# Attention: projection and routing rows in two parts, and a causal mask in fewer matmuls

## Chip, cores and metric

One core of one Trainium2 chip. The metric is the device time of one execution in microseconds (us); lower is better.

## The reference

Two transformer layers in fp32 on 16 batches of 256 tokens, width 128. Layer 0 is attention with small heads and a mixture of experts. Layer 1, whose attention the change touches, is:

```python
x = x + attn0(layernorm(x));  x = x + moe0(layernorm(x))
# layer 1: causal attention, 16 heads of 64, width 128
qkv = layernorm(x) @ W_qkv + b_qkv
scores = Q @ K.T / sqrt(64) + triu(full(-10000.0), k=1)
x = x + (softmax(scores) @ V) @ W_out + b_out
# layer 1: top-2 of 8 experts
logits = layernorm(x) @ router_w.T
x = x + sum of the two best experts' outputs, weighted by softmax of their logits
```

## The kernel before

The program runs three stages: the first layer, causal attention together with the routing of tokens to experts (`stage_causal_attention` and `Route`), and the mixture of layer 1. The change is in the second, from about 460 to 1261 us.

A batch is two tiles of 128 tokens; its 16 heads are eight pairs u = 0 to 7. Each engine has its own instruction list, written by hand as a function `step(b, ...)` for b = -1 to 15, and semaphores tie them. One step does three things, spread over the pairs: attention of batch b (`live`), the q, k and v of batch b + 1 (`prepare`), and the routing of batch b - 1 (`routed`, from b = 1 on).

- TensorE, per pair u: `near_scores` of the next batch's pair u - 1 (L1112, rough scores for the row maxima), then `half_array_scores` (L1138, three products for each of two heads and two key tiles on half of the array each, and L1141, which subtracts the maxima through a selecting matrix `sel`), `full_array_mask` (L1148, four products of an identity with `mask_k`), `make_qk` of the next batch (L1096 to L1098, two times three products), `weigh_v` of pair u - 1 (L1159, L1162) and `make_v` (L1103 to L1105). Routing adds `turn_rows` at u = 2, `make_logits` at 3, `count` at 7. After the pairs: `near_scores` and `weigh_v` of pair 7, `project` of seven of eight head groups (L1171), `turn_max` (L1123), `turn_x` (L1078), then `project` of the eighth.
- ScalarE, per pair: the exponential (L996), `qk_hi` and `qk_full` for q and for k (L1003, L1007), the copy of v (L1010). `make_v` waits for the first `qk_full`, `near_scores` for the second `qk_hi`. Routing: roots at u = 0, `normal_rows` (L782, both tiles) at u = 1, `copy_rows` at 2. After the pairs: the copies of the turned maxima and of x (L1021, L1024).
- VectorE, per pair: `row_max` of the next batch's pair u - 1 (L928), `divide` of pair u - 1 (L937, L939); in between the routing: `statistics` at u = 0, `scales` at 1, `take_logits` and `choose` at 4, `choose_more` at 5. At u = 4 also `normalised` for the batch after the next. At the end `take_ranks`, the maxima and the division of pair 7, `weigh`, `positions`, and `residual` (L946), which adds the projection to x. The next step begins with `low_x` (L917), for which `make_qk` of pair 0 waits.
- GpSimd, per pair: `add_halves` (L1044) for `weigh_v`, and `low_qk` (L1037). At the end of a step, behind `positions`, four indirect DMAs scatter the rows of batch b - 1 (L846). They stand in GpSimd's list ahead of the next step's pair 0.

The projection's output `y_ps` shares a PSUM bank with v's, and the routing's `route_ps` one with k's. SyncE and its DMA queue have no part in this stage.

Of the kernel before, what the change touches and what calls it, by code (L numbers as in the profile page):

```python
# [23 lines left out]
P = 128  # L24
# [605 lines left out]
class Route:  # L630
# [146 lines left out]
    def normal_rows(self, act, r, j):  # L777
        nc, s = self.nc, self.s
        act.wait_ge(s["scale_ready"], r + 1)
        act.wait_ge(s["dest_ready"], r + 1)  # L780
        for t in range(TT):
            last = nc.scalar.activation(self.rows[j][:, t, :, 0:P],  # L782
                                        self.x[:, bass.ds(r * TT + t, 1), :].broadcast_to([P, 2, P]),
                                        ACT.Identity, scale=self.scale[:, t:t + 1], bias=self.shift[:, t:t + 1])
        last.then_inc(s["rows_ready"], 1)
# [13 lines left out]
    def turn_rows(self, pe, r, j, psum, ident):  # L799
        nc, s = self.nc, self.s  # L800
        pe.wait_ge(s["rows_ready"], r + 1)
# [49 lines left out]
def stage_causal_attention(nc, x, mean, rstd, w, ident, ident_r, route, normalisation):  # L851

    with ExitStack() as ctx:
# [15 lines left out]
        sel = sb("sel", [P, PAIRS, P], F32R)  # L869
        masked, held = sb("masked", [P, 2, TT, T]), sb("held", [P, 1])  # L870
        mask_k = sb("mask_k", [P, TT, T], F32R)
# [9 lines left out]
        y_ps, v_ps, maxT_ps, xT_ps = misc[0][:, 1, :], misc[0][:, 1, :], misc[1][:, 0, :], near[:, 0, 0, :]  # L881
# [8 lines left out]
        with nc.Block() as block:  # L890
# [7 lines left out]
            def _(dve):  # L898
                values_bias = probs[:, 0].rearrange("p a b -> p (a b)").rearrange("p (f c) -> p f c", f=NF1)
                nc.vector.tensor_copy(values_bias, w["bv"][:].unsqueeze(2).broadcast_to([P, NF1, P])).then_inc(s["const_done"], 1)  # L900
                nc.vector.tensor_copy(sel[:], w["sel"][:].unsqueeze(2).broadcast_to([P, PAIRS, P])).then_inc(s["const_done"], 1)
                nc.vector.tensor_copy(mask_k[:], w["mask_k"][:]).then_inc(s["const_done"], 1)
                nc.vector.memset(ones[:], 1.0).then_inc(s["const_done"], 1)
                nc.vector.memset(neg_max[:], 0.0).then_inc(s["const_done"], 1)
                route.constants_of()
                dve.wait_ge(s["const_done"], 5)
# [42 lines left out]
                def step(b, i, live, prepare, more, routed, first=False, half=0):  # L949
                    if prepare:  # L950
                        low_x(b + 1, 1 - i)
                    for u in range(PAIRS):
                        if routed and u == 0:
                            route.statistics(dve, b - 1, s["x_done"])
                        if routed and u == 4:
# [7 lines left out]
                        if routed and u == 4:  # L963
                            route.choose(dve, b - 1)
                        if routed and u == 5:
# [12 lines left out]
                    if live:  # L978
# [10 lines left out]
            def _(act):  # L989
                def step(b, i, live, prepare, more, routed, first=False, half=0):  # L990
                    for u in range(PAIRS):
# [21 lines left out]
                        if routed and u == 1:  # L1013
                            route.normal_rows(act, b - 1, 1 - i)
                        if routed and u == 2:
# [16 lines left out]
            def _(pool):  # L1032
# [32 lines left out]
                pool.wait_ge(s["const_done"], 6)  # L1065
# [3 lines left out]
            def _(pe):  # L1069
# [11 lines left out]
                def make_qk(nb, u, j, live, routed):  # L1081
                    for c in range(2):
                        if u and c:
                            pe.wait_ge(s["qk_full_ready"], 2 * (NF1 * nb + u))
                            if routed and u == 3:
                                pe.wait_ge(route.s["rowsT_ready"], nb - 1)
                            if routed and u == 4:
# [3 lines left out]
                        elif c == 0:  # L1091
                            pe.wait_ge(s["x_ready"], nb + 1)
                            if live:
                                pe.wait_ge(s["x_done"], nb - 1)
# [513 lines left out]
```

## Time and profile before

| | |
|---|---|
| median of three runs | 1495.85 us (1490.91 to 1498.09) |
| profiled execution, its own time | 1498.24 us |
| its span, first to last instruction | 1496.4 us |
| busy share of the span | PE 82%, VectorE 64%, ScalarE 49%, GpSimd 47% |
| mean granted clock of TensorE | 0.917 |

PE is TensorE's matmul, PEld its weight load, DVE VectorE, ACT ScalarE, POOL GpSimd. In the rows in order of time, columns are start (us from the span's start), duration (us), engine, line of the kernel, operation, output <- inputs, shapes and count of merged instructions; in brackets the idle time of the engine just before and what ended it. A row can merge several instructions of one line, so its duration is from the first one's start to the last one's end, and neighbours overlap. The granted clock is a share of 2.4 GHz; 0.50 is 1.2 GHz.

### The profile page before, as it was taken

To read this page: it belongs to the slowest core of one execution; us is meant where nothing else is said; L and a number is where in the kernel's file an instruction comes from. 1 tells how busy PE (TensorE), PEld (TensorE's weight loads), DVE (VectorE), ACT (ScalarE), POOL (GpSimd) and SP (SyncE) were. 2 spreads that over 40 slices of the span, in tenths; PEclk is the share of its full clock that TensorE was granted. 3 is DMA by queue.
4 is the path that set the end of the run, shared out by engine and by line. 5 is a ranking of instruction groups with operands and counts; after the bars stand their busy time and mean duration, and the time that the engine had idled before them with its cause. 6 is when DMAs were issued, how large, how long until landed. Compare 5 with 4: busy or idle time off the path is not lost. (4 is left out here: it accounts for less than half of the span.)

```text
span 1496.4 us, 26958 instructions
## 1 busy us (share of the span) xinstructions
PE 1223.7 (82%) x9830; PEld 1005.2 (67%) x9830; DVE 961.7 (64%) x2724; ACT 727.4 (49%) x1534; POOL 696.7 (47%) x665
## 2 busy tenths in 40 slices
PE   0436999999945899999999999999999996399990
PEld 0115888789844777777777777777777774298980
DVE  1699988898245477766787678667776775422115
ACT  0224666666643554554455445554555532344440
POOL 0564455454003445555556554555555543255552
PEclk9857999999975799999999999999999999599996
DMA  9730000000000000000000000000000000355546
GB/s 323 310 149 1 0 0 0 0 0 1 2 1 0 1 2 7 3 8 9 8 2 9 8 9 2 9 8 8 7 4 8 9 8 8 104 197 189 200 156 184
DMA packets 48803, 73.07 MB, mean 49 GB/s; under 512 B 7197, under 2 KB 35952, under 8 KB 48048
## 3 DMA queue, kind: packets, MB, share of 16 engines
q1 hardware_dynamic: 43696, 61.28, 11.7%
q0 software_dynamic: 4992, 10.27, 1.9%
q8 instruction: 70, 1.15, 0.3%
q14 instruction: 45, 0.37, 0.1%
HBM read 22.36 MB, written 29.53 MB: 35 GB/s over the span
## 5 line engine op out<-in xcount | busy, mean ns | idle before, releaser
L937 DVE RECIPROCAL cau_recip<-cau_pv 128x256 f32<-128x256 f32 x128 | 224.8, 1756 | 157.4 <-PE cau_pv L1162 155.7
L1044 POOL TENSOR_TENSOR cau_both<-cau_probs 128x512 f32<-128x512 f32 x128 | 164.1, 1282 | 257.3 <-ACT cau_probs L996 257.0
L996 ACT ACTIVATE cau_probs<-cau_scores 128x1024 f32<-128x1024 f32 x128 | 130.7, 1021 | 206.5 <-PE cau_scores L1148 206.5
L928 DVE CUSTOM_DVE_ANT_0 cau_masked<-cau_near,all_w_c_mask_q 128x256 f32<-128x256 f32 x512 | 186.3, 420 | 68.2 <-issue 67.0
L1037 POOL TENSOR_TENSOR cau_qk_lo<-cau_qk_full,cau_qk_hi 128x256 fp32r<-128x256 f32 x256 | 182.4, 732 | 26.0 <-ACT cau_qk_full L1007 25.9
L551 PE MATMUL lat_mixed_ps<-w_b_w,lat_h 128*128 128x128 f32 x1024 | 139.3, 279 | 17.1 <-ACT lat_h L450 16.1
L1159 PE MATMUL cau_pv<-cau_probs,cau_v 128*64 128x256 f32 x1024 | 140.9, 397 | 2.9 <-POOL cau_both L1044 2.9
L551 PEld LDWEIGHTS lat_mixed_ps<-w_b_w,lat_h 128*128 128x128 f32 x1024 | 124.6, 191 | 25.7 <-ACT lat_h L450 25.7
L1385 POOL DMA_INDIRECT expert_rows<-top_y,top_dest x92 | 88.1, 957 | 92.5 <-DVE top_y L1317 71.1
L450 ACT ACTIVATE lat_h<-lat_h_ps,w_b_b 128x256 f32<-128x256 f32 x256 | 104.7, 475 | 46.5 <-PE lat_h_ps L543 45.2
L1003 ACT ACTIVATE cau_qk_hi<-cau_misc,all_w_c_bqk 128x256 fp32r<-128x256 f32 x256 | 121.6, 475 | 10.1 <-PE cau_misc L1098 10.1
L1007 ACT ACTIVATE cau_qk_full<-cau_misc,all_w_c_bqk 128x256 f32<-128x256 f32 x256 | 123.7, 483 | 0.0
L215 POOL TENSOR_TENSOR lat_weighted<-lat_scores,lat_v 128x2048 f32<-128x2048 f32 x16 | 72.3, 4518 | 86.2 <-ACT lat_scores L509 42.6
L221 POOL TENSOR_TENSOR lat_products<-lat_qk 128x2048 f32<-128x2048 f32 x16 | 74.7, 4670 | 74.3 <-DVE lat_weighted L215 56.8
L1148 PE MATMUL cau_scores<-cau_mask_k,all_ident_r 128*128 128x128 f32 (+1 forms) x512 | 98.0, 316 | 0.0
L1159 PEld LDWEIGHTS cau_pv<-cau_probs,cau_v 128*64 128x64 f32 x1024 | 62.9, 138 | 39.7 <-POOL cau_both L1044 3.1
L1317 DVE TENSOR_TENSOR top_y<-top_y_ps,top_wb 128x512 f32<-128x512 f32 x23 | 15.9, 691 | 113.3 <-PE top_y_ps L1422 113.3
L1112 PE MATMUL cau_near<-cau_qk_hi 64*128 64x256 f32 x512 | 66.5, 338 | 25.9 <-ACT cau_qk_hi L1003 23.5
L1422 PEld LDWEIGHTS top_y_ps<-top_wb,top_h 128*128 128x128 f32 x736 | 85.6, 192 | 1.9
L1422 PE MATMUL top_y_ps<-top_wb,top_h 128*128 128x128 f32 x736 | 85.7, 275 | 0.0
L1148 PEld LDWEIGHTS cau_scores<-cau_mask_k,all_ident_r 128*128 128x128 f32 x512 | 71.1, 201 | 18.2 <-issue 2.7
L541 PE MATMUL lat_h_ps<-lat_x_hi,lat_w_hi 128*128 128x256 f32 x256 | 83.3, 325 | 0.0
(283 smaller groups left out, 3207.8 us busy)
## 6 DMA issues: line engine op xcount, KB each, us to landing
token_rows<-blank SPq DMA_DIRECT2D x26, 645.0 KB, 10.7
top_wa<-top_w SPq DMA_DIRECT2D x23, 512.0 KB, 4.0
top_wb<-all_w_d_wb SPq DMA_DIRECT2D x23, 322.0 KB, 2.5
top_rows<-token_rows SPq DMA_DIRECT2D x23, 258.0 KB, 3.1
top_back<-expert_rows SPq DMA_DIRECT2D x16, 256.0 KB, 4.5
all_w_d_wb<-in_d_wb SPq DMA_DIRECT2D x1, 2576.0 KB, 15.2
all_x<-in_x SPq DMA_DIRECT2D x4, 512.0 KB, 6.1
w_b_w<-in_b_w SPq DMA_DIRECT2D x2, 1024.0 KB
```

The costliest lines, as they stand in the source:

```text
L450: last = nc.scalar.activation(h[:, e % 2, f, :], h_ps[:, e % 2, f, :], ACT.Gelu, bias=wf["b1"][:, at:at + 1])
L551: last = mm(mixed_ps[:, tile(t)], h[:, e % 2, f, tile(t)], wf["w2"][:, e * FT + f, :], start=False, stop=(e == E - 1 and f == FT - 1), ski ...
L928: last = nc.vector.tensor_tensor_reduce(out=masked[:, i, qt, :], in0=near[:, i, qt, :], in1=w["mask_q"][:, qt, :], scale=-1.0, scalar=3.0e ...
L937: nc.vector.reciprocal(recip[:], pv[u % 2][:, 1, :]).then_inc(s["recip_ready"], 1)
L996: nc.scalar.activation(probs[:, u % 2], scores[:], ACT.Exp, scale=DH1 ** -0.5)\
L1003: nc.scalar.activation(qk_hi[:, f, :], misc[c][:, 0, :], ACT.Identity, bias=w["bqk"][:, f:f + 1]).then_inc(s["qk_hi_ready"], 1)
L1007: nc.scalar.activation(qk_full[:, c, :], misc[c][:, 0, :], ACT.Identity, bias=w["bqk"][:, f:f + 1]).then_inc(s["qk_full_ready"], 1)
L1037: nc.gpsimd.tensor_tensor(qk_lo[:, f, :], qk_full[:, c, :], qk_hi[:, f, :].bitcast(F32), ALU.subtract).then_inc(s["qk_lo_ready"], 1)
L1044: nc.gpsimd.tensor_tensor(both[:, u % 2], probs[:, u % 2, :, 0:T], probs[:, u % 2, :, T:2 * T], ALU.add)\
L1148: last = mm(scores[:, i, kt * T:kt * T + n], ident_r[:], mask_k[:, kt, 0:n], start=False, stop=(kt == TT - 1), skip_group_check=True)
L1159: mm(pv[u % 2][rows(i), 0, :], v[i_v][:, kt, h * DH1:(h + 1) * DH1], probs[:, u % 2, i, kt * T:(kt + 1) * T], start=(kt == 0), stop=False, ...
L1422: last = mm(y_ps[:, k % 2, t, :], h[:, k % 2, f, t * P:(t + 1) * P], wb[k % 3][:, 0, f * D:(f + 1) * D], start=(f == 0), stop=(f == FT - 1))
```

## The change

- *Projection in two parts.* Of the eight head groups, four (`HELD` = 4) are projected at the end of the step and the other four in the next step, behind `make_qk` of pair 0. `y_ps` moves into the bank of `pv[0]`, so the first part waits until pair 6 is divided, and the next batch's `weigh_v` of pair 0 waits until the residual is added. VectorE's `residual` moves from the end of the step to pair 0 of the next, behind `low_x` and ahead of `statistics`.
- *Routing rows in two parts.* `normal_rows` does one tile at u = 1 and one at u = 2. What follows moves on by one pair: `turn_rows` and `copy_rows` to 3, `make_logits` to 4, `take_logits` and `choose` to 5, `choose_more` to 6.
- *Mask.* Of the four 128 x 128 blocks of a head, the one that is masked throughout (second key tile, first query tile) is added with the maxima: `neg_max` gets one more column that holds the constant, and `sel` gets a second half that picks it for the second key tile. The two triangles on the diagonal are added by one product of 256 columns, whose output is two blocks of the head's scores. `full_array_mask` has two products for a pair of heads and not four.
- *The wait for the turned maxima* stands behind the first tile's scores and no longer ahead of them.

```diff
-        for t in range(TT):
-            last = nc.scalar.activation(self.rows[j][:, t, :, 0:P],
...
-        last.then_inc(s["rows_ready"], 1)
+        for t in tiles:
+            nc.scalar.activation(self.rows[j][:, t, :, 0:P],
...
+                .then_inc(s["rows_ready"], 1)
...
-        pe.wait_ge(s["rows_ready"], r + 1)
+        pe.wait_ge(s["rows_ready"], TT * (r + 1))
...
-        sel = sb("sel", [P, PAIRS, P], F32R)
+        sel = sb("sel", [P, TT, PAIRS, P], F32R)
-        mask_k = sb("mask_k", [P, TT, T], F32R)
+        mask_k = sb("mask_k", [P, TT, P], F32R)
-        y_ps, v_ps, maxT_ps, xT_ps = misc[0][:, 1, :], misc[0][:, 1, :], misc[1][:, 0, :], near[:, 0, 0, :]
+        y_ps, v_ps, maxT_ps, xT_ps = pv[0][:, 0, :], misc[0][:, 1, :], misc[1][:, 0, :], near[:, 0, 0, :]
+        HELD = NF1 // 2
...
-                nc.vector.tensor_copy(sel[:], w["sel"][:].unsqueeze(2).broadcast_to([P, PAIRS, P])).then_inc(s["const_done"], 1)
+                for kt in range(TT):
+                    last = nc.vector.tensor_copy(sel[:, kt], w["sel"][:, kt, :].unsqueeze(2).broadcast_to([P, PAIRS, P]))
+                last.then_inc(s["const_done"], 1)
...
+                dve.wait_ge(s["const_done"], 5)
+                nc.vector.tensor_copy(neg_max[:, :, :, PAIRS], w["later"][:]).then_inc(s["const_done"], 1)
...
                         if routed and u == 0:
+                            residual(b - 1)
                             route.statistics(dve, b - 1, s["x_done"])
-                        if routed and u == 4:
+                        if routed and u == 5:
                             route.take_logits(dve, b - 1, route_ps)
...
-                        if routed and u == 4:
+                        if routed and u == 5:
                             route.choose(dve, b - 1)
-                        if routed and u == 5:
+                        if routed and u == 6:
                             route.choose_more(dve, b - 1)
...
-                    if live:
+                    if live and not prepare:
                         residual(b)
...
-                        if routed and u == 1:
-                            route.normal_rows(act, b - 1, 1 - i)
-                        if routed and u == 2:
+                        if routed and u in (1, 2):
+                            route.normal_rows(act, b - 1, 1 - i, [u - 1])
+                        if routed and u == 3:
                             route.copy_rows(act, b - 1, route_ps)
...
                             pe.wait_ge(s["x_ready"], nb + 1)
-                            if live:
-                                pe.wait_ge(s["x_done"], nb - 1)
...
-                        pe.wait_ge(s["maxT_ready"], b + 1)
...
+                        if u == 0 and kt == 0:
+                            pe.wait_ge(s["maxT_ready"], b + 1)
                         for i in range(2):
-                            mm(to[i], sel[rows(i), u, :], neg_maxT[rows(i), :], start=False, stop=False,
+                            mm(to[i], sel[rows(i), kt, u, :], neg_maxT[rows(i), :], start=False, stop=False,
                                skip_group_check=True)
...
-                    for kt in range(TT):
-                        for i in range(2):
-                            n = (kt + 1) * P
-                            last = mm(scores[:, i, kt * T:kt * T + n], ident_r[:], mask_k[:, kt, 0:n], start=False,
-                                      stop=(kt == TT - 1), skip_group_check=True)
+                    for i in range(2):
+                        diagonal = scores[:, i, :].rearrange("p (n c) -> p n c", c=P)[:, 0:TT * TT:TT + 1, :]
+                        last = mm(diagonal, ident_r[:], mask_k[:], start=False, stop=True, skip_group_check=True)
...
                     if u >= 2:
                         pe.wait_ge(s["heads_ready"], PAIRS * b + u - 1)
+                    elif u == 0:
+                        pe.wait_ge(s["x_done"], b)
...
-                        pe.wait_ge(s["heads_ready"], PAIRS * b + f + 1)
+                        pe.wait_ge(s["heads_ready"], PAIRS * b + max(f + 1, PAIRS - 1))
...
                             make_qk(nb, u, 1 - i, live, routed)
+                        if routed and u == 0:
+                            project(b - 1, range(HELD, NF1))
...
-                        if prepare:
-                            pe.wait_ge(s["v_ready"], PAIRS * (nb + 1))
-                        pe.wait_ge(s["x_done"], b)
-                        project(b, range(0, NF1 - 1))
+                        project(b, range(0, HELD))
...
-                    if live:
-                        project(b, range(NF1 - 1, NF1))
+                    if live and not prepare:
+                        project(b, range(HELD, NF1))
...
-    c["c_mask_k"] = later.T.reshape(TT, P, T).transpose(1, 0, 2)
-    c["c_sel"] = np.tile(np.eye(DH1, PAIRS, dtype=np.float32), (2, 1))
+    c["c_mask_k"] = np.stack([later[:P, :P].T] * TT, axis=1)
+    select = np.zeros((2, DH1, TT, PAIRS), np.float32)
+    select[:, :PAIRS] = np.eye(PAIRS, dtype=np.float32)[:, None, :]
+    select[:, PAIRS, 1] = 1.0
+    c["c_sel"] = select.reshape(P, TT, PAIRS)
+    whole = np.array([MASKED * DH1 ** 0.5, 0.0], np.float32)
+    c["c_later"] = np.broadcast_to(whole[None, :, None], (P, TT, 2))
```

## Rows read from the trace of the kernel before

**Rows 1.** Stretches from `turn_max` to `turn_max`: time, busy times, granted clock (PEclk).

```profile
543.87:591.01 47.14, 44.16 (x408) 34.82 (x407) 33.53 (x117) 25.32 (x56) 22.30 (x27) 1.00 0.01 1
...
638.36:688.53 50.17, 47.17 (x408) 37.19 (x407) 34.74 (x127) 25.32 (x56) 26.35 (x32) 0.93 0.02 7
...
688.53:737.17 48.64, 45.65 (x408) 36.13 (x407) 34.87 (x127) 25.32 (x56) 26.36 (x32) 0.96 0.02 7
```

**Rows 2.** TensorE in order of time, end of step 8, start of 9.

```profile
928.52 3.39 PE L1171 MATMUL cau_misc<-all_w_c_Wout,cau_headsT 128*128 128x128 f32 x28
...
931.75 0.38 PE L1123 MATMUL cau_misc<-all_ident,cau_neg_max 128*128 128x128 f32 x2
...
932.72 0.38 PE L1138 MATMUL cau_scores<-cau_qk_hi 64*128 64x256 f32 x2
...
933.87 0.73 PE L1148 MATMUL cau_scores<-cau_mask_k,all_ident_r 128*128 128x128 f32 x4
...
934.43 0.28 PE L1096 MATMUL cau_misc<-cau_x_hi,cau_w_hi 128*128 128x256 f32 x1
...
936.80 0.50 PE L1112 MATMUL cau_near<-cau_qk_hi 64*128 64x256 f32 x4 [1.50 <-ACT cau_qk_hi L1003]
```

**Rows 3.** ScalarE and TensorE in order of time, step 8, pair 2.

```profile
897.82 1.09 ACT L782 ACTIVATE route_rows<-all_x,route_shift,route_scale 128x256 f32<-128x256 f32 x2 [2.20 <-DVE route_shift L704]
...
900.60 0.38 PE L1103 MATMUL cau_misc<-cau_w_hi,cau_x_hi 128*128 128x256 f32 x1 [1.19 <-ACT cau_qk_full L1007]
```

**Rows 4.** VectorE, then TensorE, in order of time, step 8, pairs 4 to 6.

```profile
913.37 0.28 DVE L719 TENSOR_TENSOR route_ahead<-route_logits 128x128 f32<-128x128 f32 x1
...
914.54 0.60 DVE L151 TENSOR_SCALAR cau_xn<-all_x,all_mean,all_rstd 128x128 f32<-128x128 f32 x2
...
916.68 0.50 PE L1112 MATMUL cau_near<-cau_qk_hi 64*128 64x256 f32 x4 [0.19 <-DVE cau_neg_max L928]
```

**Rows 5.** TensorE's weight loads in order of time: a mask, and the next.

```profile
908.30 0.52 PEld L1148 LDWEIGHTS cau_scores<-cau_mask_k,all_ident_r 128*128 128x128 f32 x4
908.75 0.19 PEld L1096 LDWEIGHTS cau_misc<-cau_x_hi,cau_w_hi 128*128 128x128 f32 x1
```

**Rows 6.** VectorE in order of time, the stretch of rows 2.

```profile
925.73 1.76 DVE L937 RECIPROCAL cau_recip<-cau_pv 128x256 f32<-128x256 f32 x1 [1.15 <-PE cau_pv L1162]
...
929.65 1.75 DVE L937 RECIPROCAL cau_recip<-cau_pv 128x256 f32<-128x256 f32 x1
...
931.78 0.17 DVE L740 TENSOR_TENSOR route_place<-route_choice,route_logits 128x16 f32<-128x16 f32 x1
...
933.40 0.42 DVE L946 TENSOR_TENSOR all_x<-cau_misc,all_x 128x256 f32<-128x256 f32 x1
...
933.74 0.41 DVE L917 TENSOR_TENSOR cau_x_lo<-cau_near,cau_x_hi 128x256 fp32r<-128x256 f32 x1
```

**Rows 7.** GpSimd, then TensorE, in order of time, start of step 10.

```profile
982.04 0.19 POOL L843 TENSOR_TENSOR route_pool_held<-all_w_d_eps 128x1 f32<-128x1 f32 x1 [6.10 <-DVE route_pos L764]
...
987.20 1.30 POOL L1044 TENSOR_TENSOR cau_both<-cau_probs 128x512 f32<-128x512 f32 x1
...
985.41 0.50 PE L1112 MATMUL cau_near<-cau_qk_hi 64*128 64x256 f32 x4 [1.50 <-ACT cau_qk_hi L1003]
...
988.90 1.08 PE L1159 MATMUL cau_pv<-cau_probs,cau_v 128*64 128x256 f32 x8
```

**Rows 8.** VectorE, end of step 0; TensorE, step 15, in order of time.

```profile
544.96 0.43 DVE L946 TENSOR_TENSOR all_x<-cau_misc,all_x 128x256 f32<-128x256 f32 x1 [0.90 <-PE cau_misc L1171]
...
1230.03 1.08 PE L1159 MATMUL cau_pv<-cau_probs,cau_v 128*64 128x256 f32 x8 [2.38 <-POOL cau_both L1044]
```

**Rows 9.** VectorE, then TensorE, in order of time, the stage's start.

```profile
461.36 0.69 DVE L901 CAST cau_sel<-all_w_c_sel 128x1024 fp32r<-128x1024 f32 x1
...
463.15 0.60 DVE L151 TENSOR_SCALAR cau_xn<-all_x,all_mean,all_rstd 128x128 f32<-128x128 f32 x2
...
465.08 0.63 PE L1078 MATMUL cau_near<-all_ident,cau_xn 128*128 128x128 f32 x2
```

More of the change, by code:

```diff
@@ L775, in roots, with normal_rows @@
         nc.scalar.activation(self.root[:], self.log_var[:], ACT.Exp, scale=-0.5).then_inc(s["root_ready"], 1)
-    def normal_rows(self, act, r, j):
+    def normal_rows(self, act, r, j, tiles=range(TT)):
         nc, s = self.nc, self.s
@@ L780, in normal_rows @@
         act.wait_ge(s["dest_ready"], r + 1)
-        for t in range(TT):
-            last = nc.scalar.activation(self.rows[j][:, t, :, 0:P],
-                                        self.x[:, bass.ds(r * TT + t, 1), :].broadcast_to([P, 2, P]),
-                                        ACT.Identity, scale=self.scale[:, t:t + 1], bias=self.shift[:, t:t + 1])
-        last.then_inc(s["rows_ready"], 1)
+        for t in tiles:
+            nc.scalar.activation(self.rows[j][:, t, :, 0:P],
+                                 self.x[:, bass.ds(r * TT + t, 1), :].broadcast_to([P, 2, P]),
+                                 ACT.Identity, scale=self.scale[:, t:t + 1], bias=self.shift[:, t:t + 1])\
+                .then_inc(s["rows_ready"], 1)
     def copy_rows(self, act, r, psum):
@@ L904, in _ @@
                 nc.vector.memset(neg_max[:], 0.0).then_inc(s["const_done"], 1)
+                dve.wait_ge(s["const_done"], 5)
+                nc.vector.tensor_copy(neg_max[:, :, :, PAIRS], w["later"][:]).then_inc(s["const_done"], 1)
                 route.constants_of()
-                dve.wait_ge(s["const_done"], 5)
+                dve.wait_ge(s["const_done"], 6)
                 dve.wait_ge(route.s["const_done"], 4)
@@ L1063, in step @@
                         route.scatter(pool, b - 1, 1 - i)
-                pool.wait_ge(s["const_done"], 6)
+                pool.wait_ge(s["const_done"], 7)
                 run(pool, step)
@@ L1084, in make_qk @@
                             pe.wait_ge(s["qk_full_ready"], 2 * (NF1 * nb + u))
-                            if routed and u == 3:
+                            if routed and u == 4:
                                 pe.wait_ge(route.s["rowsT_ready"], nb - 1)
-                            if routed and u == 4:
+                            if routed and u == 5:
                                 pe.wait_ge(route.s["logits_ready"], nb - 1)
@@ L1193, in step @@
                             make_v(nb, u, 1 - i)
-                        if routed and u in (2, 3, 7):
+                        if routed and u in (3, 4, 7):
                             if prepare:
                                 pe.wait_ge(s["qk_full_ready"], 2 * (NF1 * nb + u) + 2)
-                            if u == 2:
+                            if u == 3:
                                 route.turn_rows(pe, b - 1, 1 - i, route_ps, ident)
-                            if u == 3:
+                            if u == 4:
                                 route.make_logits(pe, b - 1, route_ps)
@@ L1224, in _ @@
                 turn_x(0)
-                pe.wait_ge(s["const_done"], 6)
+                pe.wait_ge(s["const_done"], 7)
                 run(pe, step)
```

## The prediction

> **What bounds the kernel now.** I read the page first, for shares, then the stretches between one `turn_max` and the next, then the instructions of one step on each engine with the waits beside them, and last the clock of each stretch.
>
> The page gives PE the most busy time, and in the attention stage it is nearly full: a step of one batch takes 47 to 50 us with PE busy 44 to 47 of it, VectorE 34 to 35, ScalarE 25, GpSimd 22 to 26 [rows 1]. So PE sets the step, and what it still waits for is short and regular. There are two waits per step. Near the start of a step, after the products q and k of pair 0 of the next batch, `near_scores` waits 1.50 us for ScalarE's `qk_hi` [rows 2]. In pair 2, `make_v` waits 1.2 us for `qk_full`, because ScalarE did both tiles of `route_rows` late, which in turn had waited 2.2 us for VectorE's `route_shift` [rows 3]. A third wait, 0.19 us on VectorE's row maxima, follows `choose` and `normalised` in one pair [rows 4].
>
> The clock is a third item. Of 14 periods (`turn_max` of batch b to that of b+1, from 543.87 to 1221.87), five show a granted clock of 1.00 (the first: 47.14 us), six show 0.96 and last 48.6, three show 0.93 and last 50.17 [rows 1]. In the last two kinds the clock falls from 2.4 to 1.2 GHz behind the 1.50 us wait. A fall costs 1.5 us (48.64 - 47.14) or 3.0 (50.17 - 47.14); 6 x 1.5 + 3 x 3.0 = 18 us in all, 1.3 per step. The waits of 1.2 us have none behind them.
>
> **The change, part by part.**
>
> *Mask.* Per pair, four full-width products become two. Four identity loads start within 0.45 us (908.30 to 908.75, where the next group's begins), so 0.1125 us each, and the 128-column products come no faster than the 256-column ones [rows 5]. Two fewer make 0.225 us. The two that stay write two 128-column blocks 256 columns apart; no row shows such an output. Lower bound of the gain: each costs double, 2 x 0.1125 more, and the gain is 0. Upper bound: the matmuls themselves, 0.56 us from the first mask to the first q product (933.87 to 934.43) for four, so 0.28 [rows 2]. I take 0.225, since the output still is 256 columns of one bank. The block that they no longer write (keys 128 to 255, queries 0 to 127) comes with the maxima's products, which keep their number and size: cost 0.
>
> The Trainium skill ("TensorE: Matmul & The Clock Gate", Back-to-back issue gap) gives 134 cycles for 128 columns and 262 for 256. By it the mask falls from 2 x 134 + 2 x 262 to 2 x 262 cycles, an estimate of 0.11 us at 2.4 GHz. The rows, with equal 0.1125 us for both sizes, speak for the larger gain; what the lower one gives is a rival below.
>
> *Boundary of a step.* Last four heads' projection (16 products) moves from the end of step b to behind `make_qk` of pair 0 in the next. Take the reciprocal of pair 6 (925.73) as zero; VectorE's order from there is fixed: low half of x (`low_x`) starts at 933.74, after maxima, two divisions, `weigh`, `positions` and the residual [rows 6]. The residual (0.34) is moved behind it, so it starts at 933.40 and ends at 933.81, about 933.87 for PE. PE: projection from 928.52, 28 products in 3.23 us = 0.115 each; 16 take 1.85, so `turn_max` at 930.37 (VectorE's last maxima are in at 929.73: no stall), `turn_x` 0.43 for both, scores 1.15 and mask 0.34: ready for `make_qk` at 932.35 [rows 2]. It then waits 1.52 us for x_lo. The wait at `near_scores` goes (ScalarE's chain of four `qk` activations runs while the moved projection does), and the wait at `make_qk` takes its place. `make_qk` 0.71 and projection 1.85 later, `near_scores` starts at 936.50 instead of 936.80. The wait for `maxT`, moved behind the first scores, is covered as it was: six of 16 score products (0.43 of 1.15) stand where four projection products stood (0.46). With the mask of pair 7 (0.225), less 0.1 that VectorE is late at pair 6 by the sums below, the stretch from pair 7 to the next `near_scores` gains 0.43.
>
> *Pair 1.* `weigh_v` waits for GpSimd's sum, which is behind four scatters: 6.46 us from `positions` to its end (982.04 to 988.50), and begins 3.08 before `near_scores` instead of 3.37 (it is 0.3 behind, as PE is ahead). It is there 3.38 after `near_scores`; PE would be at 3.49 - 0.23 = 3.26 [rows 7]. Gain 0.1. The residual (0.43) and the statistics start now when the moved projection ends, about as `near_scores` does; `weigh_v` of pair 0, which waits for that residual (its output bank), comes 3.3 us later, and `scales` behind the first division, later still: cost 0. Without that cover the residual alone would stall PE by its 0.4 us.
>
> *Pair 2.* Half of `route_rows` (0.5 us of 1.0) leaves ScalarE's path [rows 3]: `make_v` is 0.5 earlier. The mask's gain vanishes here, since PE still waits 1.0 us. The other tile fits into ScalarE's idle time at the end of pair 2. Turning rows moves to pair 3, logits to 4: same instructions, cost 0.
>
> *Pairs 3 to 6.* 4 x 0.225 = 0.90, and the 0.19 wait, since `choose` and `normalised` now lie in different pairs: 1.09. VectorE's work per pair is 3.5 (division 2.13; maxima 1.4, which is 925.73 to 929.65 less a division and 0.4 for the ranks [rows 6]) against PE's 4.52; with `choose` (1.17 [rows 4]) 4.7. Carrying these on, maxima 5 end 0.2 us before PE asks, and the division of pair 6 is 0.1 late: cover that is nearly gone.
>
> A step gains 0.43 + 0.10 + 0.50 + 1.09 = 2.12 us. Batches 1 to 13: 27.6. Batch 14 without the boundary: 1.9. Batch 0: no routing, so x_lo is there in time (VectorE was idle 0.90 us before the residual) and the boundary gains 1.8, with 8 masks 3.6 [rows 8]. Last batch: its pair 0 waits 2.38 us for GpSimd's sum [rows 8] as before, then six masks, 1.4. Constants: one more copy of `sel` (0.6), less 0.2 for the mask, plus one small copy, about 0.7 on VectorE, hidden: xn ends at 463.75, and PE, behind its bias products, turns it at 465.08 [rows 9]. Bounds 0 and 0.7; I take 0. Sum: 34.5.
>
> *Clock.* The new wait is as long as the old, but is followed by 22 full-width products and not by `near_scores`. No row shows that order. Bounds per step: no fall (all 18 us come back), or 3.0 each time (13 x 3.0 = 39, 21 more than now). I take half of now, 9 back.
>
> 1498.2 (own time) - 34.5 - 9 = 1454.7. The profiled execution lies 2.4 above the median 1495.85, so 1452.3, say 1453.
>
> **Rivals.**
>
> Clock falls fully behind every wait: 1453 + 9 + 21 = 1483. For it: nine of 14 fell, and three at full price. Against: five did not. Chance 0.13.
>
> Mask buys less. By the cycle table named above the spacing follows the columns, and half of the gain is lost: 0.115 x about 6 pairs x 15 batches = 10 us, 1463. If blocks apart cost double, 21 us, 1474. Equal spacing speaks against the first, nothing against the second. Chance 0.17.
>
> x_lo isn't late, and no clock falls: 13 x 1.5 more and 9: 1425. It needs VectorE 1.5 us earlier; its rows from 925.73 on have no idle time. Chance 0.10.
>
> VectorE becomes the bound: after `choose` the maxima come 1 us late, each of pairs 6, 7 and the boundary shifts, 1.5 to 2 us per step are lost: 2.1 - 2 leaves nothing but batch 0, the ends and noise in the clock: about 1490. Chance 0.07.
>
> Slower: two falls of the clock per step, behind the wait at `make_qk` and again behind those of pairs 1 and 2 (0.1 and 1.0 us, close together now). At 3.0 each, 13 x 6.0 = 78 against the 18 of now: 1498.2 - 34.5 - 18 + 78 - 2.4 = 1521. It turns into a loss above 4.2 us of clock per step. Waits of 1.2 us had no fall behind them. Chance 0.05.
>
> **How the numbers follow.** Forecast 0.48, its own range 1440 to 1466. Range for eight in ten: the rivals of clock and mask at the top, 1483, and most of the way to 1425 below: 1430 to 1483. A difference under 0.5% (7.5 us, 1488 to 1503) can't be told from none. Faster 0.87, same 0.08, slower 0.05: the last rival is the slower case, the VectorE case and part of the clock case are the middle.
>
> **What would show it.** Mask groups of two, 0.225 us shorter. No wait at `near_scores` of pair 0, but one of about 1.5 us on VectorE's `x_lo` at the first q product of a step; `make_v` of pair 2 waiting 1.0 instead of 1.2. Steps at full clock of 45.0 us instead of 47.16. Wrong if the new wait is absent or above 2.5 us, if `near_scores` of pairs 5 to 7 waits for maxima, or if more than nine steps show a clock below 1.00.

## The result, and the profile after

| | before | after |
|---|---|---|
| median, timed side by side | 1494.43 us (1490.91 to 1498.09) | 1444.37 us (1442.10 to 1446.96) |
| ratio, 95% interval | | 0.9654 (0.9629 to 0.9680) |
| profiled execution, its own time | 1498.24 us | 1442.10 us |
| busy share: PE, VectorE, ScalarE, GpSimd | 82, 64, 49, 47% | 82, 67, 51, 48% |

The change makes the kernel 50 us faster; 1453 was forecast, in a range of 1430 to 1483. Single executions that were slower as a whole, as one of 1540 us with the projection alone, are left out of the ratios and medians below.

The stretches between one `turn_max` and the next answer to [rows 1]. After, the first two steps, a middle one and the last full one; behind the time come the length of the stretch and the busy time of each engine, and the granted clock is the third number from the end:

```profile
495.15:537.24 42.09, 40.59 (x365) 31.27 (x366) 27.98 (x90) 23.57 (x50) 21.93 (x25) 0.96 0.01 2
537.24:580.31 43.07, 42.15 (x392) 33.01 (x391) 33.38 (x117) 25.26 (x56) 22.25 (x27) 1.00 0.01 1
625.58:670.68 45.10, 42.47 (x392) 33.08 (x391) 34.98 (x127) 25.43 (x56) 26.30 (x32) 1.00 0.02 7
1121.80:1166.87 45.07, 42.43 (x392) 33.03 (x391) 34.46 (x125) 25.45 (x56) 26.30 (x32) 1.00 0.03 8
```

The 13 stretches from 580.31 on last 45.07 to 45.27 us, and each has a granted clock of 1.00. Before, nine of 14 had less. What PE waits for between 580 and 1180 us (total, times, longest):

```profile
PE cau_misc L1100 <- DVE cau_x_lo L922: 17.1, 13, 1.4
PE cau_misc L1107 <- ACT cau_qk_full L1013: 17.0, 13, 1.3
PE cau_pv L1164 <- POOL cau_both L1050: 4.2, 2, 4.0
```

The third line is one wait of 4.0 us in the last step and a short one. Two waits of 1.31 us a step are left: at the first q product for `x_lo` (it took the place of the wait at `near_scores`) and at `make_v` of pair 2 for `qk_full`. PE's own rows at the start of a step, for [rows 2]:

```profile
943.04 0.50 PE L1152 MATMUL cau_scores<-cau_mask_k,all_ident_r 128*128 128x256 f32 x2
944.85 0.38 PE L1100 MATMUL cau_misc<-cau_x_hi,cau_w_hi 128*128 128x256 f32 x1 [1.31 <-DVE cau_x_lo L922]
...
945.67 1.95 PE L1176 MATMUL cau_pv<-all_w_c_Wout,cau_headsT 128*128 128x128 f32 x16
947.55 0.51 PE L1116 MATMUL cau_near<-cau_qk_hi 64*128 64x256 f32 x4
...
949.68 0.50 PE L1152 MATMUL cau_scores<-cau_mask_k,all_ident_r 128*128 128x256 f32 x2
950.02 0.28 PE L1100 MATMUL cau_misc<-cau_x_hi,cau_w_hi 128*128 128x256 f32 x1
...
958.26 0.38 PE L1107 MATMUL cau_misc<-cau_w_hi,cau_x_hi 128*128 128x256 f32 x1 [1.31 <-ACT cau_qk_full L1013]
```

The mask takes 950.02 - 949.68 = 0.34 us; it took 0.56 [rows 2]. The projection moved behind `make_qk` (945.67) covers ScalarE's chain, and `near_scores` at 947.55 waits for nothing. VectorE, ScalarE and GpSimd ahead of the second wait, in order of time, for [rows 3]:

```profile
953.70 1.42 POOL L1043 TENSOR_TENSOR cau_qk_lo<-cau_qk_full,cau_qk_hi 128x256 fp32r<-128x256 f32 x2
...
954.26 0.42 DVE L944 TENSOR_TENSOR cau_headsT<-cau_pv,cau_recip 128x256 f32<-128x256 f32 x1
954.60 0.55 DVE L699 TENSOR_SCALAR route_half_var<-route_moments 128x2 f32<-128x2 f32 x1
955.19 0.16 DVE L700 TENSOR_TENSOR route_square<-route_root 128x2 f32<-128x2 f32 x1
...
955.77 0.16 DVE L704 SCALAR_TENSOR_TENSOR route_shift<-route_moments,route_scale 128x2 f32<-128x2 f32 x1
...
955.97 0.60 ACT L782 ACTIVATE route_rows<-all_x,route_shift,route_scale 128x256 f32<-128x256 f32 x1 [2.59 <-DVE route_shift L704]
```

ScalarE stands 2.59 us at the first tile's rows, until VectorE has made the shift (955.77), with the exponential and the copies of pair 2 queued behind it. The first operation of `scales`, on 128 x 2 numbers, takes 0.55 us and ends (955.15) when GpSimd's `low_qk` does (955.12); the next ones take 0.16.

### The profile page after: what moved, and what is told of

Its sections match the earlier page's. It is cut to its first block and busy times, and to the rows that moved or that the text cites. A ratio compares the mean times of both kernels' runs of the same rounds, so it can differ in the third digit from the quotient of the medians.

```text
span 1440.3 us, 26433 instructions
## 1 busy us (share of the span) xinstructions
PE 1177.1 (82%) x9574; PEld 961.2 (67%) x9574; DVE 964.7 (67%) x2726; ACT 728.8 (51%) x1534; POOL 695.9 (48%) x665
## 5 line engine op out<-in xcount | busy, mean ns | idle before, releaser
L933 DVE CUSTOM_DVE_ANT_0 cau_masked<-cau_near,all_w_c_mask_q 128x256 f32<-128x256 f32 x512 | 186.4, 420 | 24.4 <-issue 22.6
L1100 PE MATMUL cau_misc<-cau_x_hi,cau_w_hi 128*128 128x256 f32 x256 | 77.4, 302 | 18.6 <-DVE cau_x_lo L922 18.1
L1141 PE MATMUL cau_scores<-cau_qk_hi 64*128 64x256 f32 x512 | 77.2, 297 | 0.8 <-ACT cau_probs L1002 0.8
L1167 PE MATMUL cau_pv<-cau_both,cau_ones 128*64 128x256 f32 x512 | 77.5, 381 | 0.0
```

Source lines behind the costliest of these rows:

```text
L933: last = nc.vector.tensor_tensor_reduce(out=masked[:, i, qt, :], in0=near[:, i, qt, :], in1=w["mask_q"][:, qt, :], scale=-1.0, scalar=3.0e ...
```

## Experiments

Each ratio is to the kernel before, timed beside it on one chip.

**One part undone.** Three kernels are the changed one with one part as it was: four mask products and the old `sel` and `mask_k`; `normal_rows` for both tiles at u = 1 and what follows one pair earlier; seven of eight groups projected at the end and `residual` there. Their diffs are the parts of the diff above, reversed, as for the rows:

```diff
-                        if routed and u in (1, 2):
-                            route.normal_rows(act, b - 1, 1 - i, [u - 1])
+                        if routed and u == 1:
+                            route.normal_rows(act, b - 1, 1 - i)
...
-                        if routed and u == 5:
+                        if routed and u == 4:
                             route.choose(dve, b - 1)
```

> The changed kernel with the mask as it was (four products per pair, selecting matrix and constants of before); projection and routing rows in two parts. If every mask product on a path that PE sets costs its load spacing of 0.1125 us, pairs 1 and 3 to 7 grow by 0.225 us and pairs 0 and 2 hide it behind their waits: 6 x 0.225 x 14 steps, and some 3 us in steps 0 and 15, about 1466 us. If the spacing follows the columns (half the saving), about 1455. In both no fall of the clock in steps 2 to 13; if the clock's return hung on the shorter steps and not on the projection, falls come back and it is 1475 to 1485.

> The changed kernel with both tiles of the routing rows in pair 1 and the later routing steps where they were before. By the chain of ScalarE in pair 2, the wait of make_v grows from 1.31 to about 1.8 us (0.5 per step, 14 steps: 7 us), and the wait for the maxima behind choose and normalised comes back (0.2 per step): about 1454 us. If the length of a wait alone decides whether the clock falls, a wait of 1.8 brings falls, 1.5 to 3 us per step more: 1470 or above. If the row part is worth nothing: 1444.

> The changed kernel with seven of eight head groups projected at the end of a step, residual there, and the wait for the maxima ahead of the scores; mask and rows as changed. The 1.50 us wait at near_scores returns and the one at the first q product goes. By the sums of the prediction that alone is 0.3 per step and 1.8 in step 0, about 6 us: 1450. If the clock stayed up because of the moved projection, falls behind near_scores return in more than half of the steps, 18 us: 1468. If the clock stayed up for another reason (shorter steps, the mask), no falls: 1450.

**One part alone** in the kernel before.

> The kernel before with the routing rows in two parts alone. Undoing this part in the changed kernel cost 36 us. If the parts added up, it would bring 36 us alone: 1495 - 36 = 1459 us. Theory of the parts meeting: what it undid there was mostly a wait for VectorE's maxima, held up by GpSimd beside xn, that only the projection's new order brings about, and the falls of the clock with it. Alone it takes 0.5 us from make_v's wait and the 0.19 us of near_scores in 13 steps, 9 us, and the wait of 1.5 us at near_scores with the falls behind it stays: about 1486 us (1480 to 1490).

> The kernel before with the projection in two parts alone, old mask and old rows. Undoing this part in the changed kernel cost 9 us; if the parts added up: 1495 - 9 = 1486 us. Theory of the parts meeting: the steps at full clock with this part and the mask were 47.2 us, so without the mask's 1.1 us some 48.3, which is 1.2 longer than before's 47.14, 16 us over 13 steps; fewer falls of the clock (5 of 12 at 1.45 us and not 18 us) give back 11: about 1500 us (1492 to 1506), no gain at all.

Measured, with the usual step at full clock, the steps below 1.00 of the 13 from the third on, and the longest wait that recurs in a step (its mean):

| parts in it | median us | ratio (95%) | step at 1.00 | below 1.00 | longest wait |
|---|---|---|---|---|---|
| none (before) | 1494.4 | 1 | 47.1 to 47.4 | 9 | 1.51 `near_scores` |
| projection | 1484.6 | 0.9906 (0.9882 to 0.9931) | 47.16 | 6 | 1.45 `make_v` |
| rows | 1478.2 | 0.9865 (0.9839 to 0.9891) | 46.2 | 10 | 1.51 `near_scores` |
| mask, projection | 1480.6 | 0.9884 (0.9862 to 0.9907) | 47.24 | 5 | 1.78 `make_v` |
| rows, projection | 1463.4 | 0.9770 (0.9749 to 0.9790) | 46.2 | 0 | 1.07 `x_lo` |
| mask, rows | 1453.3 | 0.9704 (0.9683 to 0.9724) | 45.1 | 4 | 1.37 `near_scores` |
| all (after) | 1444.4 | 0.9654 (0.9629 to 0.9680) | 45.1 | 0 | 1.31 both |

In ratios times 1494, rows bring 20 us alone and the projection 14, and the two together 34, so these two add up. The mask brings 17 on top of both, 24 on the rows alone, and 3 on the projection alone (17.3 - 14.0). By the intervals each of these differences is good to some 5 us, so the 3 can't be told from none. Of the expectations for one part alone, the 9 us of the rows were too low by 8, and the theory of no gain for the projection missed by 15; what came, 1484.6, is what adding up gave (1486). What meets is mask and old rows: with the old rows and the old mask (projection alone) `near_scores` waits 0.18 us for maxima, with the old rows and the new mask 1.37.

Of the parts undone, the old mask came near its first figure (1463.4 for 1466). The old projection, at 1453.3 with four falls, lies between its theories of none and of more than half. The old rows cost 36 us; that lies in the second theory's "1470 or above", but the largest part is a wait that no theory had, taken up below.

A step at full clock with the rows alone, and with rows and projection:

```profile
876.75:922.97 46.22, 43.95 (x409) 34.78 (x407) 34.77 (x127) 25.26 (x56) 26.34 (x32) 1.00 0.02 7
```

```profile
632.29:678.50 46.21, 44.16 (x409) 34.81 (x408) 35.04 (x127) 25.40 (x56) 26.29 (x32) 1.00 0.03 7
```

At full clock the projection part changes a step by nothing: 46.22 to 46.21, 47.14 to 47.16, 45.11 to 45.10. It swaps one wait for another. Without the new mask it does bring the boundary forward, but pair 2 takes that back. `near_scores` of pair 0, `make_v` of pair 2 and the next `near_scores` of pair 0, before and with the projection alone:

```profile
790.84 0.50 PE L1112 MATMUL cau_near<-cau_qk_hi 64*128 64x256 f32 x4 [1.50 <-ACT cau_qk_hi L1003]
801.80 0.39 PE L1103 MATMUL cau_misc<-cau_w_hi,cau_x_hi 128*128 128x256 f32 x1 [1.21 <-ACT cau_qk_full L1007]
838.00 0.50 PE L1112 MATMUL cau_near<-cau_qk_hi 64*128 64x256 f32 x4 [1.50 <-ACT cau_qk_hi L1003]
```

```profile
740.16 0.50 PE L1112 MATMUL cau_near<-cau_qk_hi 64*128 64x256 f32 x4
751.36 0.39 PE L1103 MATMUL cau_misc<-cau_w_hi,cau_x_hi 128*128 128x256 f32 x1 [1.46 <-ACT cau_qk_full L1009]
787.33 0.50 PE L1112 MATMUL cau_near<-cau_qk_hi 64*128 64x256 f32 x4
```

The stretch with the boundary falls from 36.20 to 35.97 us, the one from `near_scores` to `make_v` grows from 10.96 to 11.20. On the way to `make_v`, GpSimd's `low_qk` and the first operation of `scales`, again before and with the projection alone:

```profile
796.76 1.42 POOL L1037 TENSOR_TENSOR cau_qk_lo<-cau_qk_full,cau_qk_hi 128x256 fp32r<-128x256 f32 x2
798.02 0.18 DVE L699 TENSOR_SCALAR route_half_var<-route_moments 128x2 f32<-128x2 f32 x1
```

```profile
746.32 1.41 POOL L1039 TENSOR_TENSOR cau_qk_lo<-cau_qk_full,cau_qk_hi 128x256 fp32r<-128x256 f32 x2
747.34 0.43 DVE L699 TENSOR_SCALAR route_half_var<-route_moments 128x2 f32<-128x2 f32 x1
```

In both, that operation starts 7.18 us behind `near_scores`. But `low_qk`, whose list stands behind the scatters, starts 6.16 behind it for 5.92, and the operation lasts until `low_qk` ends, 0.25 us longer. With the new mask and rows the projection part changes neither stretch by more than 0.02; there the wait for `x_lo` is 1.31 and not 1.07.

The gain of the projection part is in the clock (10 falls to none between the two rows above, 4 to none in the last two lines of the table) and in the first two steps. With the old projection and all else new, a second step and two later ones:

```profile
538.74:583.36 44.62, 42.19 (x392) 33.02 (x391) 33.35 (x117) 25.29 (x56) 22.24 (x27) 1.00 0.01 1
...
628.63:674.75 46.12, 43.79 (x393) 34.22 (x391) 34.55 (x127) 25.29 (x56) 26.27 (x32) 0.96 0.02 7
674.75:719.86 45.11, 42.37 (x392) 33.09 (x391) 34.95 (x127) 25.37 (x56) 26.28 (x32) 1.00 0.02 7
```

The second step is 1.55 longer than after's 43.07, and a fall costs 1.0 us.

**Why the old rows cost so much.** With the old rows and the other two parts, VectorE at the end of pair 4, GpSimd in pair 5, and PE behind them:

```profile
901.60 1.57 DVE L151 TENSOR_SCALAR cau_xn<-all_x,all_mean,all_rstd 128x128 f32<-128x128 f32 x2
...
901.75 1.33 POOL L1050 TENSOR_TENSOR cau_both<-cau_probs 128x512 f32<-128x512 f32 x1 [1.86 <-ACT cau_probs L1002]
...
904.70 0.51 PE L1116 MATMUL cau_near<-cau_qk_hi 64*128 64x256 f32 x4 [1.37 <-DVE cau_neg_max L933]
```

The two operations of xn, which [rows 4] show with 0.60 together, last until GpSimd's sum ends at 903.08, with `choose` just ahead of them; then `near_scores` waits 1.37 us for maxima, in 12 steps. The next run takes the meeting away and leaves the old rows:

```diff
-                        if more and u == PAIRS // 2:
+                        if more and u == PAIRS - 2:
                             normalised(b + 2)
```

> The changed kernel with the old rows (choose in pair 4, both tiles of the rows at the end of pair 1), which took 1480.55 us, and one move: VectorE normalises the batch after next in pair 6 and no longer in pair 4, so that it doesn't meet choose. Theory A: old rows cost so much there because choose and xn stand in one pair, xn is held to 1.57 us by GpSimd's add_halves, and near_scores then waits 1.37 us in 12 steps. Then that wait goes: steps at full clock of 45.9 us for 47.23, 16 us less, 1464 us (1459 to 1468); the waits of 1.80 at make_v and 1.3 at the first q product stay, and falls of the clock with the former. Theory B: VectorE is too full for pairs 4 to 7 wherever xn stands, and pair 6 only hands the delay to the end of the step, to x_lo: 1475 to 1483 us.

1465.64 us, ratio 0.9788 (0.9748 to 0.9828), as theory A had it. The wait for maxima is gone and the other two stand:

```profile
PE cau_misc L1107 <- ACT cau_qk_full L1013: 23.4, 13, 1.8
PE cau_misc L1100 <- DVE cau_x_lo L922: 17.1, 13, 1.4
```

A step at full clock takes 45.80 for 47.24, but nine of 13 steps now show a clock of 0.96. So of the 34 us that the new rows are worth here, 14 (0.9884 to 0.9788) come from parting xn and `choose`. The other 20 lie in the longer step at full clock (45.80 for 45.10, 13 x 0.70 = 9, of which the longer wait at `make_v` is 13 x 0.49 = 6) and in the falls of the clock that recur with that wait (nine of about 1.4 us, 12).

**The wait for x_lo.** First made longer, by three idle writes ahead of `low_x`:

```diff
+        spare = sb("spare", [P, 3, T])
...
                     if prepare:
+                    if prepare and b >= 0:
+                        for n in range(3):
+                            nc.vector.memset(spare[:, n, :], 0.0)
```

> The changed kernel with three idle writes of 128x256 on VectorE ahead of low_x, some 0.2 us each, so that the wait at the first q product is about 1.9 us in place of 1.31, and longer than the 1.50 us behind which the clock fell before. If what follows the wait matters (22 full-width products), no fall: 0.6 x 13 steps, about 1452 us. If the length of the wait decides, falls come in most steps at 1 to 3 us each: 1465 to 1490.

1459.83 us, ratio 0.9752 (0.9715 to 0.9789). The wait grows to 2.06 us on average. At full clock a step gets only 0.3 longer (45.39), as `make_v` waits 0.92 for 1.31, but eight of 13 steps now have falls, about 1.6 us each. So the length of the wait brings falls, as the second theory had it, at less than its range. Such a step at its end, the wait at its start, and the clock in stretches of one microsecond:

```profile
959.69 0.39 PE L1104 MATMUL cau_misc<-cau_x_hi,cau_w_hi 128*128 128x256 f32 x1 [2.07 <-DVE cau_x_lo L923]
```

```profile
957.00:958.00 1.00, 0.62 (x6) 0.30 (x2) 0.84 (x6) 0.34 (x1) 0.00 (x0) 1.00 0.00 0
...
961.00:962.00 1.00, 1.00 (x7) 1.00 (x7) 0.00 (x0) 0.91 (x3) 0.69 (x2) 0.50 0.20 66
963.00:964.00 1.00, 1.00 (x7) 0.78 (x7) 0.06 (x1) 0.00 (x0) 0.97 (x2) 0.50 0.08 25
...
955.46:1002.43 46.97, 43.98 (x393) 34.55 (x391) 35.34 (x130) 25.36 (x56) 26.30 (x32) 0.96 0.02 7
```

PE stops at about 957.6 and starts at 959.69; from 961 to 964 it runs at 1.2 GHz, busy throughout.

Then the wait was taken away: `low_x` goes ahead of `weigh` and `positions`.

```diff
-                    if prepare:
+                    if prepare and b < 0:
                         low_x(b + 1, 1 - i)
...
                         divide(b, PAIRS - 1)
+                    if more:
+                        low_x(b + 2, i)
```

> The changed kernel with low_x right behind the division of pair 7, ahead of weigh and positions, so that x_lo is there when PE comes to the first q product. If PE's own waits are all that counts, 1.31 x 13 = 17 us come off: 1427. If GpSimd's sum for weigh_v of pair 0 is next (it stands behind four scatters, which wait for positions, now 0.34 later), the wait moves there, some 1.7 us per step, and the time is 1444 to 1449.

1449.08 us, 0.9702 (0.9660 to 0.9744): no gain. `weigh_v` of pair 0 waits instead, 1.91 us on average, for GpSimd's sum, which the four scatters hold up, and six of 13 steps show a clock of 0.96:

```profile
PE cau_pv L1166 <- POOL cau_both L1052: 24.8, 13, 2.1
PE cau_misc L1109 <- ACT cau_qk_full L1015: 10.7, 10, 1.3
```

**The scatters.** As above, and the scatters stand behind GpSimd's work of pairs 0 and 1 of the next step, one tile each (the cut leaves out a counter for the semaphore that keeps these operations in order):

```diff
-                    if routed:
+                        if b >= 2 and u in (0, 1):
+                            route.scatter(pool, b - 2, i, [u])
+                    if routed and not prepare:
```

> low_x early as in the run above, and the four scatters of a step moved behind GpSimd's work of pairs 0 and 1 of the next step (two and two; in the last step they stay). If GpSimd's sum is what takes the first run's gain, it is free here: 1.31 + 0.07 per step, 13 steps, and up to 4 us in the last step, which waits for that sum: about 1423. If the time stays at 1444, something else holds the boundary.

1416.03 us, 0.9459 (0.9422 to 0.9496), 28 us better than after. A step takes 43.28 us at full clock; no step from the third on shows a lower clock, and one recurring wait is left, 1.18 on average. The scatters were not moved alone, so what each of the two moves is worth by itself is not shown:

```profile
PE cau_misc L1116 <- ACT cau_qk_full L1020: 15.4, 13, 1.5
```

**The wait at make_v.** Two ways to take it away. First `scales` ahead of the division of pair 0 in VectorE's list:

```diff
+                        if routed and u == 1:
+                            route.scales(dve, b - 1)
                         if live and u:
                             divide(b, u - 1)
-                        if routed and u == 1:
-                            route.scales(dve, b - 1)
```

> The changed kernel with VectorE's scales of the routing ahead of the division of pair 0, in the idle time behind the first maxima. By the chain scales, routing rows, exponential, qk_full, make_v the wait of 1.31 us in pair 2 goes in 14 steps, 18 us: 1426, and the first of the scales' instructions, which takes 0.55 us and ends with GpSimd's low_qk, takes about 0.2. If the wait in pair 2 has another cause (GpSimd's sum, the copy of v), nothing: 1444.

1441.38 us, 0.9635 (0.9601 to 0.9669): 3 us and not 18, which by the intervals can't be told from none, and a step still takes 45.1 us. The operations of `scales`, all on 128 x 2 numbers (busy time, and mean nanoseconds behind the comma):

```profile
L701 DVE TENSOR_TENSOR route_half_var<-route_square,route_half_var 128x2 f32<-128x2 f32 x14 | 28.3, 2023 | 0.5
L699 DVE TENSOR_SCALAR route_half_var<-route_moments 128x2 f32<-128x2 f32 x14 | 9.5, 682 | 0.6 <-ACT route_root L775 0.6
...
L700 DVE TENSOR_TENSOR route_square<-route_root 128x2 f32<-128x2 f32 x14 | 8.5, 610 | 0.5
```

In the kernel after, L699 took 542 ns on average and the other two 161. One of them beside GpSimd, and the last of the maxima ahead:

```profile
952.55 0.42 DVE L933 CUSTOM_DVE_ANT_0 cau_masked<-cau_near,all_w_c_mask_q 128x256 f32<-128x256 f32 x1
...
953.50 1.41 POOL L1043 TENSOR_TENSOR cau_qk_lo<-cau_qk_full,cau_qk_hi 128x256 fp32r<-128x256 f32 x2
...
954.35 2.17 DVE L701 TENSOR_TENSOR route_half_var<-route_square,route_half_var 128x2 f32<-128x2 f32 x1
955.16 1.28 POOL L1050 TENSOR_TENSOR cau_both<-cau_probs 128x512 f32<-128x512 f32 x1
```

L701 ends at 956.52, just behind GpSimd's sum (956.44). VectorE is then late, and what `make_v` no longer waits (0.52 and not 1.31) `near_scores` waits for maxima:

```profile
PE cau_near L1116 <- DVE cau_neg_max L933: 9.6, 13, 0.9
PE cau_misc L1107 <- ACT cau_qk_full L1013: 6.8, 13, 0.5
```

The second way takes ScalarE's rows out of the path and leaves VectorE's order alone: both tiles at the end of pair 2, in the changed kernel and in the one with the scatters moved.

```diff
-                        if routed and u in (1, 2):
-                            route.normal_rows(act, b - 1, 1 - i, [u - 1])
+                        if routed and u == 2:
+                            route.normal_rows(act, b - 1, 1 - i, range(TT))
```

> The changed kernel, but both tiles of the routing rows are made at the end of pair 2 on ScalarE, none at the end of pair 1. Theory A: the 1.31 us that make_v of pair 2 still waits in the changed kernel come from ScalarE, which stands at the rows of tile 0 until VectorE's scales are done, with the exponential and the four q and k copies of pair 2 behind it. Then that wait goes from each of 13 steps: 45.1 - 1.3 = 43.8 us a step, 1444 - 17 = 1427 us, and ScalarE makes both rows (1.2 us) in its idle time ahead of the exponential of pair 3. Theory B: VectorE is too close behind, and a wait of near_scores for the row maxima takes half of it, as in the kernel with the scales ahead of the division: 1435 to 1441 us. Theory C: the rows in two parts are needed, since turn_rows of pair 3 then waits for the second tile: 1444 us or more.

> The changed kernel with low_x ahead of weigh and positions, the scatters behind GpSimd's pairs 0 and 1 of the next step, and both tiles of the routing rows at the end of pair 2. The run with the first two of these left one wait in a step of 43.28 us, 1.13 us of make_v in pair 2 for ScalarE's qk_full. Theory A: it goes as well, 42.15 us a step (PE's busy time), 1416 - 13 x 1.1 = 1402 us. Theory B: VectorE's maxima come too late and take it back: 1410 to 1416 us.

1426.22 us, 0.9526 (0.9504 to 0.9549), and 1397.11 us, 0.9328 (0.9311 to 0.9346): theory A in both (1427 and 1402). The second is the best of all, 47 us below after. A step of it has no idle time of PE left, 42.08 busy in 42.08:

```profile
790.00:832.08 42.08, 42.08 (x393) 33.00 (x391) 34.68 (x127) 25.39 (x56) 26.30 (x32) 1.00 0.03 8
```

## Why the prediction was right, and which of its terms were not

In profiled executions the gain is 1498.2 - 1442.1 = 56.1 us. The steps of batches 2 to 13 gave 42.5: at full clock they fell by 2.05 each, 24.6, and 17.9 are falls that did not come back. The other 13.6 lie outside, 1.85 of them ahead of the first `turn_max` (497.00 to 495.15), which lies anywhere from 494.86 to 499.12 in the kernels tried.

*Steps at full clock: right.* 2.12 us were forecast, 45.0 for a step; 2.05 and 45.1 came. That the sum is so near is in part luck, as two errors cancel. The mask brought 1.1 for some 1.2 and the projection nothing for 0.3, but the rows, alone, brought 0.95 (47.16 to 46.21) for 0.69 (0.50 and the 0.19 wait). Most of what the rows brought beyond the forecast is at `turn_rows`, which was put at nothing: in pair 2 it began 0.39 us behind the last product of `make_v` (802.53 and 802.14, before), just after ScalarE's second `qk_full` (802.47), for which it waits by the code, and in pair 3 only 0.15 behind it (1088.12 and 1087.97, rows alone).

*Mask: right.* 0.225 per pair were forecast, from four loads that [rows 5] show only together; 0.56 became 0.34, and with and without it a step takes 45.10 and 46.21, 1.1, which is five pairs of eight. The rival that it buys less fell. By the cycle table that the prediction cites of the Trainium skill, which is given there for isolated products, it would have been an estimated 0.11 a pair. The Trainium skill ("TensorE: Matmul & The Clock Gate", LDWEIGHTS) also reckons a load by its columns alone, for 128 columns an estimated 107 ns, and the trace agrees with this, 0.1125 us from load to load [rows 5].

*Boundary: the place right, the size not.* The wait at `near_scores` went and one at the first q product for `x_lo` came, as forecast, at 1.31 for 1.52. But of the gain of 0.43 only the mask's 0.225 came: the projection part changes a full-clock step by nothing in three pairs of kernels. The prediction let a gain of PE at the boundary pass through pair 2, where PE still waits for a chain over GpSimd, VectorE and ScalarE that did not come forward with it; without the new mask, 0.23 us were gained at the boundary and 0.24 lost there.

*Pair 2: the mechanism incomplete.* `make_v` was to wait 1.0 and waits 1.31. The prediction let VectorE's `scales` keep their length; the first of them takes 0.55 for 0.18 beside GpSimd. That ScalarE's stand at the rows is what makes `make_v` wait is shown by moving the rows to the end of pair 2: the wait goes, and 18 us with it.

*Pairs 3 to 6: right,* but the 0.19 us for `choose` and `normalised` in one pair was the small end of it. With the mask's faster PE and the old rows this meeting costs 1.37 us a step: the rival in which VectorE becomes the bound, as it would have been without the new rows.

*Clock: the term that was mis-sized.* 9 us were taken, half of what the falls cost before; 17.9 came back in batches 2 to 13. No row of before showed the new order of work, and the prediction took half of what could come back. The runs show the upper end of the gain: no fall in 78 steps of six kernels, 13 in the profiled execution of each, whose waits are 1.31 or less on average (this one, old mask, early scales, rows in pair 2, and both with the scatters moved), and 4 to 10 falls in 13 steps where a wait of 1.37 to 2.06 recurs. Lengthening this one wait to 2.06 brings eight back. The length does not order the number of falls (1.51 has nine and 10, 2.06 eight, 1.91 six, 1.78 five, 1.80 nine), and why a given step is spared stays open.

*First steps.* Outside batches 2 to 13 the sum held 9.1; 11.8 came, without the 1.85 above. Steps 0 and 1 gave 4.8 and 4.1 us, where old projection leaves 1.5 and 1.55 of these behind: step 1 has no wait for `x_lo`, as nothing is routed in the step before it.

Against the forecast for its own time, 1454.7, the profiled 1442.1 lies 12.6 lower: 8.9 are the clock's term, 2.7 the first steps and the ends, 1.85 lie ahead of the first `turn_max`, and the steps at full clock take 0.8 off. The clock is thus the term that was furthest off.

## What to carry to other kernels

A wait that is only swapped for another of its length can still pay, through the clock: compare the granted clock of the steps and not only the sum of the waits. When an engine's instruction waits at the head of its list, ask what stands behind it: putting the rows of routing behind the copies that PE needs, the scatters behind the sums that PE needs, and `low_x` ahead of the routing's last work of a step, gave 47 us more without taking out any work. A gain ahead of a wait is lost there unless what ends the wait comes earlier too. Parts of one change meet where an engine's slack is used twice; test each alone and undone before giving it a price.

## What the runs showed of the hardware

Some VectorE instructions last as long as a GpSimd instruction beside them. An operation on 128 x 2 numbers took 0.16 us alone, 0.55 beside `low_qk`, and 2.02 on average from `low_qk` across the sum behind it; xn took 1.57 for 0.60. The row maxima (L933 at 952.55, 0.42 us) ran at their usual length in the middle of a GpSimd sum. The Trainium skill ("SBUF — State Buffer", Who interferes with whom) says that an instruction of VectorE with two inputs in SBUF, or in one of its modes with two ports, which `tensor_scalar` can take, contends with a GpSimd instruction that reads SBUF, and one with at most a single input there, outside these modes, does not. The trace agrees: L701 reads two tiles of SBUF and took 2.17, and the maxima, with one of their inputs in PSUM, were not held. By the same section of the Trainium skill the instruction that is issued first holds the shared ports and the other is blocked until it ends. Here the trace differs in part: L701 started at 954.35, ahead of the sum (955.16), and was still not done when that sum ended (956.44). In which mode xn ran the trace does not show.
